# Moving the two-tile chunk of an attention and FFN kernel from sixth place to last

**Profile.** The page is one execution under the profiler, slowest core; times in us unless marked ns, Lnnn a source line. Parts: engine busy times, 40 slices in busy tenths (PEclk is TensorE's granted clock), DMA queues, the critical chain, the costliest instruction groups (busy, mean ns, idle before and its releaser), DMA issues.

```text
span 1281.0 us, 18853 instructions; the slowest of 8 cores (1274.4 to 1281.0 us)
## 1 busy us (share of the span) xinstructions
PE 1236.5 (97%) x5990; PEld 587.1 (46%) x5990; DVE 661.6 (52%) x1131; ACT 549.6 (43%) x870; POOL 184.2 (14%) x298
## 2 busy tenths in 40 slices
PE   4998799999999999989999999999999999999997
PEld 2443354444444455474444444444444444444443
DVE  3421664654652674353543452342748677667745
ACT  3631481571274155172741571264144344534442
POOL 5000211211210221111101110101102111211111
PEclk9999899999999999999999999999999999999999
DMA  9997614204212221223222212212995456436341
GB/s 163 161 170 167 215 59 107 83 33 106 84 59 58 83 83 51 82 75 107 75 67 83 82 34 75 83 42 45 181 233 144 120 108 164 135 97 133 99 132 67
DMA packets 99107, 132.70 MB, mean 104 GB/s; under 512 B 68369, under 2 KB 68369, under 8 KB 97218
## 3 DMA queue, kind: packets, MB, share of 16 engines
q1 hardware_dynamic: 92578, 108.17, 30.1%
q0 software_dynamic: 6288, 23.07, 11.3%
q10 hardware_dynamic: 144, 0.26, 0.1%
HBM read 96.55 MB, written 41.98 MB: 108 GB/s over the span
## 4 chain that ended last, share of the span: by engine, by line
PE 84%; another core or an unknown queue 7%; DMA 3%; DVE 3%; issue 1%; ACT 1%; POOL 0%; SPq 0%; DVEq 0%; ACTq 0%; POOLq 0%
PE ps_s L404 29%; PE ps_o L375 28%; PE ps_r L841 9%; PE ps_v L811 9%; PE ps_k L827 8%; DMA xa<-xin 1%; DMA x1d<-xres 1%; DVE st L559 0%; DVE st L560 0%; PE ps_m L448 0%; DVE xr L763 0%; DMA xres<-xin 0%; DVE xres L591 0%; DVE xk L759 0%
## 5 line engine op out<-in xcount | busy, mean ns | idle before, releaser
L404 PE MATMUL ps_s<-lnT,K_sb 128*128 128x512 bf16 (+3 forms) x2304 | 447.9, 357 | 5.9 <-ACT gT L519 4.8
L375 PE MATMUL ps_o<-V_sb,gT 128*128 128x512 bf16 x1984 | 435.5, 381 | 12.4 <-DVE xres L591 9.2
L404 PEld LDWEIGHTS ps_s<-lnT,K_sb 128*128 128x128 bf16 x2304 | 225.4, 98 | 227.7 <-issue 11.8
L375 PEld LDWEIGHTS ps_o<-V_sb,gT 128*128 128x128 bf16 x1984 | 194.5, 99 | 247.3 <-issue 18.5
L657 DVE TENSOR_TENSOR acc<-acc,sq 128x512 f32<-128x512 f32 (+3 forms) x270 | 171.0, 633 | 180.9 <-ACT sq L499 176.5
L519 ACT ACTIVATE gT<-ps_s 128x512 bf16<-128x512 f32 (+3 forms) x288 | 157.4, 547 | 137.2 <-PE ps_s L404 136.8
L277 POOL TENSOR_TENSOR st<-st,mhalf 128x1 f32<-128x1 f32 x97 | 72.6, 748 | 733.0 <-DVE st L584 278.7
L499 ACT ACTIVATE sq<-gT 128x512 f32<-128x512 bf16 (+3 forms) x288 | 164.9, 575 | 5.8 <-DVE acc L657 4.0
L475 ACT ACTIVATE xres<-xres,st 128x1024 f32<-128x1024 f32 x32 | 36.7, 1148 | 211.4 <-POOL st L280 204.4
L811 PE MATMUL ps_v<-Wv_sb,kact 128*128 128x512 bf16 x512 | 115.7, 379 | 0.0
L841 PE MATMUL ps_r<-Wr_sb,xr 128*128 128x512 bf16 x512 | 115.7, 379 | 0.0
(11 more groups left out here) (78 smaller groups left out, 649.1 us busy)
## 6 DMA issues: line engine op xcount, KB each, us to landing
xres<-xin SPq DMA_DIRECT2D x34, 512.0 KB, 3.7
x1d<-xres SPq DMA_DIRECT2D x32, 512.0 KB, 3.1
x1b<-x1d SPq DMA_DIRECT2D x32, 512.0 KB, 5.0
out<-ob SPq DMA_DIRECT2D x31, 512.0 KB, 2.9
xa<-xin SPq DMA_DIRECT2D x30, 512.0 KB, 4.3
V_sb<-vv POOLq DMA_DIRECT2D x8, 1024.0 KB, 73.0
ln2d<-ln2b SPq DMA_DIRECT2D x32, 256.0 KB, 2.2
K_sb<-kT POOLq DMA_DIRECT2D x7, 1024.0 KB, 29.4
```

What stands on the lines that cost most here:

```text
L375: m = e.matmul(out_of(t)[:, h * 512:(h + 1) * 512], gT[:, kt * 512 + i * 128:kt * 512 + (i + 1) * 128], V_sb[:, kt * D + h * 512:kt * D + ...
L404: m = e.matmul(pss[g % 3][:, 0:n], K_sb[:, kt * D + d * 128:kt * D + (d + 1) * 128], lnT[:, d * 512:d * 512 + n], start=(d == 0), stop=(d ...
```

**Old kernel.**

| what | us |
|---|---|
| median of 3 runs | 1283.81 |
| profiled execution, its own time | 1282.02 |
| its span on the slowest core | 1281.0 |
| TensorE matmul busy | 1236.5 (97%) |
| VectorE busy | 661.6 (52%) |
| ScalarE busy | 549.6 (43%) |
| GpSimd busy | 184.2 (14%) |

**Reference program.**

```
h  = layernorm(x)                         # x: 32768 x 1024
g  = gelu(h @ K.T)                        # K: 4096 x 1024
a  = (g / norm(g) * sqrt(4096)) @ V       # V: 4096 x 1024
x1 = x + layernorm(a)
z  = layernorm(x1); zp = z of the row before (zeros ahead of a sequence's first row)
xr = mu_r*z + (1-mu_r)*zp;  xk = mu_k*z + (1-mu_k)*zp
y  = sigmoid(xr @ Wr) * (square(relu(xk @ Wk)) @ Wv)
out = x1 + layernorm(y)
```

**Modification.** The sizes of the chunks change from (4,3,4,4,3,2,4,4,4) to (4,3,4,4,3,4,4,4,2). Rows of every chunk but the second are now normed between the score blocks of the chunk before (`late`). The first two row loads of the second chunk wait for block 1 of V instead of block 4. The load of the halo's row is issued ahead of the later row loads of the sixth chunk. The mixing of the first FFN block stands ahead of the statistics of all tiles in the last chunk, where it stood behind its first tile.

```diff
-TILES = (4, 3, 4, 4, 3, 2, 4, 4, 4)
+TILES = (4, 3, 4, 4, 3, 4, 4, 4, 2)
...
 def late(c):
-    return 0 if c == 0 else 2 if TILES[c] == 2 else 99
+    return 0 if c == 0 else 99
...
-                e.wait_ge(a["vld"][4], 16)
+                e.wait_ge(a["vld"][1], 16)
                 load_x(1, 0)
                 load_x(1, 1)
                 for c in range(NCH):
                     if c + 1 < NCH:
+                        if c == HALO_END:
+                            e.wait_ge(a["hm"], 1)
+                            e.dma_start(out=hacc[0:1, :], in_=xh[0:1, :]).then_inc(a["hx"], 16)
                         for i in range(ITEMS[c + 1]):
                             if i >= 2:
                                 load_x(c + 1, i)
                         if c == HALO_END:
-                            e.wait_ge(a["hm"], 1)
-                            e.dma_start(out=hacc[0:1, :], in_=xh[0:1, :]).then_inc(a["hx"], 16)
                             e.wait_ge(a["hl"], 1)
...
+                    if c == NCH - 1:
+                        b_mix(e, 0)
                     for i in range(2 if c == 0 else 0, TILES[c] - 1):
                         attn_stats(c, i)
                         attn_rows(T0[c] + i)
...
-                        if c == NCH - 1 and i == 0:
-                            b_mix(e, 0)
```

**Forecast.** TensorE was taken to bound the kernel, its work unchanged. The 11 us stall for Wv plus 2 at the halo, less 4 at the narrow chunk and 1 at the start, made 8 us slower: 1291 us, range 1279 to 1300.

**Effect.** The kernel now needs 1.6% more time.

The changed kernel took 1304.08 us, the median of 4 runs (1302.44 to 1305.22); the kernel before took 1284.47 us beside it. The ratio is 1.0158, with a 95% interval of 1.0145 to 1.0170: the change costs 20 us.

The account below looks back on a forecast made before the run.

Parts of the forecast that it names:

- its main reason: End of the value products: two tiles cover the weights' loads for 28 us, where four tiles covered 56 us.
- the stop at the FFN's start: FFN's start: TensorE needs Wv 45 us behind the values' start, Wv lands at about 56, so TensorE stalls 11 us.
- the cost beside the halo's row: Fifth chunk: it now packs four norms beside the halo's work, put at 2 us lost.
- only TensorE's waits could move: Whole kernel: TensorE's work stays the same in sum, so only its waits can change.
- Wv's landing: FFN weights: Wv expected at about 56 us behind the values' start, against 53 us in the kernel before.
- swallows ScalarE's late relus: FFN's start: the 11 us stall for Wv was to contain ScalarE's late relus there too.
- the single stop: FFN's start: the wait for Wv, 11 us, the only loss the sum counts there.
- The two small gains: First chunk's end, 1 us gained by earlier loads of x; narrow chunk's scores, 4 us back.
- Earlier rows at the start: First chunk's end: earlier loads of x shorten the 9.2 us residual wait, V's last blocks arrive later; 1 us gained.
- The narrow chunk's waits for the gelu: Sixth chunk's scores: TensorE waits 4.8 us for gelu; placed last, with no norms to pack, 4 us come back.

**Why the prediction had the direction and missed the size.**

The prediction said 8 us slower, 1291 us, within 1279 to 1300; the kernel became 20 us slower, 1304 us. The way and its main reason were right, and two terms of the sum were too small: the stop at the FFN's start and the cost beside the halo's row. That only TensorE's waits could move was not quite so either: its busy time grew by 4.7 us, as products behind the waits ran at a lower clock.

**Main cause: the weights' transfers lost their cover.** The last value products shrank from 56 us for four tiles to 28 us for two, and the loads of the FFN's weights, which can start only when the last scores are done and the first block's turned rows have arrived (11.7 us later here), no longer fit under them. The stage from the end of the value products to the FFN's second block grew from 43.3 to 64.1 us. Two runs show the cause from both sides: with an eighth of the weights transferred, and the order of all instructions as in the changed kernel, that stage took 43.1 to 44.5 us and the kernel lost 0.3% instead of 1.58%; and the kernel before, in its old order but with the weights issued 17 us ahead of the K products instead of 46, took 1304.4 us beside 1281.4. In the kernel before the stores of normed rows took 10.7 us in the median beside the weights too, but TensorE still had value products to run.

**The arrival was forecast well, in part by luck, and its price was not.** The prediction put Wv's landing at 56 us behind the start of the last values; it was 57 (969.2 less 911.9). But it got there from 53 us, the middle of Wv's two halves, and 3 us for more transfers beside them. TensorE needs both halves; the second had landed at 56.6 us in the kernel before already, and moved by 0.7. From the landing the prediction made one stop of 11 us, a wait for Wv that "swallows ScalarE's late relus". The size of this stop held roughly, its cause did not: without stops the first V product would have started at 957.3 us (940.1 and 13.8 for the K and 3.45 for the R products), and it started at 971.5, 14.1 us late. That was 1.9 us for Wk, 10.1 for relus and some 2 more, 1.6 of them at the lower clock at which TensorE began again after the longest wait. That wait, of 7.85 us, hung on a store of normed rows that took about 15.8 us beside the weights. The relus held TensorE so long that Wv had landed when its turn came; with ScalarE's last second-layernorm moved behind the K products, TensorE waited 4.0 to 6.9 us for Wv itself.

**The step that failed is the single stop.** The prediction counted the turned rows of the second block only as load that delays the weights. They were delayed themselves: their issues took 24.6 us, where they took 8.1 in the kernel before and 5.9 with an eighth of the weights. So VectorE could start to mix the second block only at 977.4, it reached its gate (the multiplication that frees a PSUM buffer) only behind that, and a V product waited another 6.55 us and then ran 1.8 us longer at the lower clock. This stop of 8.4 us is missing in the sum. With the first stop's 14.1 it makes 22.5 us; the kernel before lost 1.8 us at this place, and the difference is the 20.7 or so that were measured on the slowest cores. Over all cores the first stop was 11 to 15 us and the second 2.5 to 8.5; with an eighth of the weights the second is gone on every core.

**The halo's place was named and sized too small: 2 us forecast, 7.6 measured.** The fifth chunk's scores now hold four norms of the next chunk's rows beside the finish of the halo, the one row ahead of a core's own. GpSimd's order put the third norm's scalars behind the halo row's; ScalarE waited for them, and TensorE waited 4.63 us for ScalarE. That wait brought the lower clock with it: the last 48 products took 10.6 us where the rate of the others makes 7.8. With two of the four norms moved behind the scores, 7.6 us came back.

**The two small gains were about right.** Earlier rows at the start: 1 us forecast, 1.5 measured on the slowest cores, with the wait for the residual row down from 9.2 to 1.9 us and the waits for V's blocks up from 2.3 to 9.0, the trade that was expected. This stage scatters by core (67.8 to 73.1 us before); its median went from 70.1 to 69.1 us, and to 66.5 in the run with both costs out, so 1.5 is no exact size. The narrow chunk's waits for the gelu: 4 us forecast, 2.7 measured; they fell from 4.8 to 2.3 us. The two waits behind norms of the next chunk's rows (1.13 and 1.38 us) are gone; the other three stay, two of them behind the residual and the second layernorm of the chunk before, which are still packed among the narrow scores. With an eighth of the weights and two of the four norms moved, so with both costs taken out, the kernel was 0.4% faster than the one before, which agrees.

**What to carry to other kernels.**

A short last stage shortens whatever hides behind it. Before making it shorter, list the transfers that start with it, and for each the first instruction that needs it; and count the small transfers that queue beside a bulk load as late too, with the engines that wait for them in a fixed order, since each can be a stop of its own. Work packed into a stage joins the order of every engine that it passes: here one wait of GpSimd for another row stopped ScalarE and TensorE.

**What the runs showed of the hardware.**

Two waits of TensorE cost more than their length. The view by stretches of the changed kernel shows TensorE's busy time, the granted clock, the share of the DMA engines and GB/s; first of the fifth chunk's scores, around the wait of 4.63 us:

```profile
470.00:489.00 19.00, 19.00 (x118) 1.00 0.29 90
490.00:494.60 4.60, 0.00 (x0) 0.89 0.00 0
494.60:498.00 3.40, 3.38 (x11) 0.50 0.02 5
498.00:502.00 4.00, 4.00 (x19) 0.70 0.00 1
```

and of the FFN's first K products:

```profile
957.00:964.60 7.60, 0.00 (x0) 0.78 1.02 172
964.60:968.00 3.40, 3.32 (x8) 0.50 0.99 171
968.00:972.00 4.00, 4.00 (x20) 1.00 1.05 180
```

Behind each of the two waits TensorE began at 0.50 of full speed, the level of 1.2 GHz. The wait of 4.63 us cost 2.8 us more in this way, that of 7.85 us 1.6 (eight products took 3.35 us, where the rate of the others makes 1.73). The Trainium skill, page TensorE: Matmul & The Clock Gate, section What's actually happening, states that the array's clock is gated by how busy it has been, with a full and a half level; the trace agrees, the 0.70 being a stretch that holds both.

The second surprise is how far a full set of DMA engines reaches: issuing the second block's four turning transfers held SyncE's queue for 24.64 us beside the weights (23.2 to 24.8 by core), and 5.91 us when an eighth of the weights was moved. Which part of an issue waits, no run here shows.
